# Attention stage: the transposed output is copied ahead of the keys, and TensorE turns it back just ahead of the next values product

## The diff under test

VectorE's `evac_o` moves ahead of `evac_k` in its round, and TensorE's `tr_o` moves from behind `s1` to behind `s2`, just ahead of `av`. The instructions, tiles, buffers and waits stay the same.

```diff
@@ VectorE, stage C, one round
                         gn, t1 = later(i, t, 1)
+                        if there(i - 1):
+                            evac_o(T - 4, t)
                         if there(gn):
                             evac_k(T + 1, t1)
-                        if there(i - 1):
-                            evac_o(T - 4, t)
                         if there(i):
                             maxima(T, p, t)
@@ TensorE, stage C, one round
                             tr_k(T + 1, p if t1 else 1 - p, t1, gn)
                         if there(i):
                             s1(T, t % 2, t)
-                        if there(i - 1):
-                            tr_o(T - 4, t % 2)
                         if there(gn) or there(gm):
                             wait(t_, c_qqT, T + 1)
...
                         if there(gs):
                             s2(T - 2, t % 2, ts)
+                        if there(i - 1):
+                            tr_o(T - 4, t % 2)
                         gm, tm = later(i, t, -3)
                         if there(gm):
                             if tm == 0:
                                 t_.wait_ge(c_vx, gm + 1)
                             av(T - 3, tm % 2, p if t == 3 else 1 - p, tm)
```

## What the kernel has to compute

```python
x = x + _L1_xattn_ref(_layernorm(x), ctx_1024, ctx_1024, 16)

def _L1_xattn_ref(q, k, v, num_heads):
    ...
    q = q * cos + rotate_half(q) * sin
    k = k * cos + rotate_half(k) * sin
    bias = alibi_slopes(nh)[:, None, None] * rel
    scores = jnp.einsum('bqhd,bkhd->bhqk', q, k) * scale + bias[None]
    attn = jax.nn.softmax(scores, axis=-1)
    out = jnp.einsum('bhqk,bkhd->bqhd', attn, v)
    return out.reshape(B, T, H)
```

## The kernel as it stood

| what | value |
|---|---|
| median of 3 runs (lowest to highest) | 720.18 us (718.13 to 720.97) |
| the profiled execution: its time, and the span of its trace | 720.69 us, 718.7 us |
| mean granted TensorE clock in that execution, share of full speed | 0.871 |
| busy share of the span: TensorE, VectorE, ScalarE, GpSimd | 72%, 76%, 71%, 60% |
| `evac_o` (L498): first and last start | 318.0 us, 569.8 us |
| one `evac_o` copy (L498), median of 64 | 413 ns |
| one `maxima` (L491), mean of 64 | 1220 ns |
| one query copy (L806), mean of 66 | 986 ns |
| one exponential (L811), mean of 64 | 1029 ns |

### One profiled run, no edit

How to read it: one execution, slowest core, us unless ns; L and a number is a source line. 1 busy time by engine, 2 the same in 40 slices (tenths; PEclk the granted TensorE clock), 3 DMA queues, 4 the chain that set the end, 5 groups by cost and what they waited for, 6 DMA issues and landing times. The chain is left out here.

```text
span 718.7 us, 24049 instructions
## 1 busy us (share of the span) xinstructions
PE 516.3 (72%) x8486; PEld 338.0 (47%) x8486; DVE 547.8 (76%) x1899; ACT 510.2 (71%) x876; POOL 427.8 (60%) x682
## 2 busy tenths in 40 slices
PE   2577759999999998576676666576667556665564
PEld 2466624444444444355555455454555334433343
DVE  5789857888787875578888588778887658787884
ACT  3256567686868775588878588858887377777775
POOL 5223215454544546787778588858882267777774
PEclk9679979999999999659999799979998856677777
DMA  9812120000000000000000000000000001111111
GB/s 264 267 46 73 30 59 1 1 1 1 0 0 0 0 0 1 16 17 18 18 19 18 18 18 22 29 4 17 4 4 3 3 0 31 31 29 29 40 33 44
DMA packets 33174, 21.76 MB, mean 30 GB/s; under 512 B 1729, under 2 KB 30913, under 8 KB 33090
## 3 DMA queue, kind: packets, MB, share of 16 engines
q1 hardware_dynamic: 31216, 19.50, 9.3%
q10 hardware_dynamic: 1874, 1.06, 0.5%
HBM read 16.36 MB, written 4.19 MB: 29 GB/s over the span
## 5 line engine op out<-in xcount | busy, mean ns | idle before, releaser
L937 PE MATMUL ps<-convT,vT 128*128 128x512 f16 x576 | 137.7, 385 | 1.3 <-ACT vT L732 1.3
L703 ACT ACTIVATE n<-X,nbias,rstd 128x128 f32 (+1 forms) x256 | 105.3, 485 | 47.0 <-POOL nbias L553 46.7
L431 DVE TENSOR_REDUCE habs<-h 128x1 f32<-128x512 f32 x128 | 85.6, 680 | 27.8 <-ACT h L743 21.2
L551 POOL TENSOR_TENSOR rstd<-veps,mhalf 128x4 f32<-128x4 f32 x64 | 64.9, 1014 | 68.7 <-DVE veps L362 58.0
L806 ACT COPY qqT<-ps 128x1024 f16<-128x1024 f16 (+1 forms) x66 | 65.1, 986 | 54.9 <-PE ps L985 54.9
L960 PE MATMUL ps<-wT,hqT 128*128 128x128 f16 x512 | 60.7, 253 | 53.1 <-ACT hqT L749 53.1
L483 DVE TENSOR_SCALAR kbd<-ps,tables 128x512 f16<-128x512 f16 x128 | 55.9, 478 | 53.4 <-PE ps L985 53.2
L584 POOL TENSOR_SCALAR hq<-h,hs 128x512 f16<-128x512 f32 x128 | 89.0, 696 | 10.0
L749 ACT ACTIVATE hqT<-ps 128x512 f16<-128x512 f16 x128 | 76.2, 595 | 19.3 <-PE ps L951 16.8
L937 PEld LDWEIGHTS ps<-convT,vT 128*128 128x128 f16 x576 | 53.0, 99 | 58.0 <-ACT vT L732 5.2
L960 PEld LDWEIGHTS ps<-wT,hqT 128*128 128x128 f16 x512 | 35.1, 110 | 94.2 <-ACT hqT L749 77.8
(11 more groups left out here) (108 smaller groups left out, 1217.0 us busy)
## 6 DMA issues: line engine op xcount, KB each, us to landing
ctxb<-in_ctx SPq DMA_DIRECT2D x32, 256.0 KB, 2.9
out<-X SPq DMA_DIRECT2D x16, 256.0 KB, 2.3
wall<-in_L_ffn_w ACTq DMA_DIRECT2D x4, 256.0 KB
qp<-in_operand_pads SPq DMA_DIRECT2D x8, 128.0 KB, 4.2
kp<-in_operand_pads SPq DMA_DIRECT2D x8, 128.0 KB, 3.3
X<-in_x SPq DMA_DIRECT2D x1, 512.0 KB, 5.2
tables<-in_rope_tables SPq DMA_DIRECT2D x1, 321.0 KB, 5.6
pad<-in_operand_pads SPq DMA_DIRECT2D x1, 288.0 KB, 17.0
```

The lines of the kernel that those rows point to most:

```text
L431: V.tensor_reduce(habs[:, t:t + 1], h[:, t, :], AX.X, ALU.max, apply_absolute_value=True).then_inc(w["h_chain"], 1)
L551: POOL.tensor_tensor(rstd[:, :], veps[:, :], mhalf[:, :], ALU.pow).then_inc(rstd_ready[s], 1)
L703: o = S.activation(n[:, p, t, :], xt_(i, t), ACT.Identity, bias=nbias[:, t:t + 1], scale=rstd[:, t:t + 1])
L937: T_.matmul(hid, vT[:, p, tap, vh, 2 * t:2 * t + 2, :].rearrange("p b q -> p (b q)"), convT[:, wh, tap, :], start=first_mm, stop=False)
```

## On the chip

Run time went down by 3.2%.

The changed kernel takes 696.28 us (median of 4; 695.47 to 696.96) against 719.32 us for the kernel before. The ratio is 0.9678, with a 95% interval of 0.9651 to 0.9704: 3.2% faster. The forecast was 701 us, between 689 and 713.

A forecast was written before the change was run, and what follows sets the result against it. The prediction took a 3.80 us loop of handoffs in the attention stage, with no engine full, to bound the kernel. Rounds falling to 3.5 us, 64 x 0.3 = 19 us, gave 701 us, range 689 to 713.

The forecast's parts named there:

- loop of handoffs: Attention stage: handoffs from one key transpose to the next set the round, 3.80 us, with about 1 us stopped at the output's turn.
- The sum: Attention stage: 64 rounds at 0.3 us less each give 19 us, all on the path.
- the 0.3: Attention stage: estimated fall of a round from 3.80 to 3.5 us, as not all of the 1.3 us can be kept.
- GpSimd's wait for ScalarE's cast of the queries: Attention stage: 28.1 us of GpSimd standing, named among the groups' own handoffs that keep part of the gain away.
- A loop of 2.5 us: Attention stage: queries transposed right behind the first scores, at 438.2 instead of 439.5, take 1.3 us off the loop.
- the late turn: TensorE in the attention stage: moving the output's turn takes it and both VectorE copies out of the loop, 1.3 us less.
- the early copy: VectorE in the attention stage: the output is copied ahead of the keys, in time in which VectorE idles; no separate size.
- The way to slower: VectorE: reciprocal waits for the late turn, next keys come late; 0.15 us more per round, 730 us; chance of slower 0.06.

## Review

### Why the prediction was right

**The main cause.** The kernel before was bound, in its attention stage, by a loop of handoffs and not by the work of an engine: keys' transpose, first scores, two VectorE copies (keys, then output), the output's turn, the queries' transpose, ScalarE's copy of the queries, and round again in about 3.80 us. TensorE stood 58.0 us in that stage for the copy of the output. The change takes the copies out of the loop, and 0.5 us of that wait is left; a group of four rounds fell from 15.45 to 14.23 us and the kernel from 719.32 to 696.28. The length of the loop counts, and not the wait by itself: with the copy alone moved ahead 9.5 us of the wait were left, with the turn alone moved 9.0, and each took the whole gain.

**The sum.** The prediction took 0.3 us off each of 64 rounds, 19 us, for 701 us. In the steady groups it is 1.22 us per four rounds, 0.305 a round, which is 19.5 us for 64. That it came so close is partly luck: the 0.3 was an estimate with the cause for stopping there left open, and no sum behind it. The remainder, up to the 23.5 us by which the spans of the two traces differ, came where the rounds are not steady. The additions to x, one per group, give the account: the first comes at 331.55 us in place of 333.72 (2.2 us), and from the first to the last of the 16 it is 215.44 us in place of 237.68, 22.2 us less. Of these, the two groups in which the program's loop repeats fell from 21.38 and 20.87 us to 18.51 and 18.65, 5.1 us together, about twice what two steady groups gave; the other 13 gave 17.1. About 0.9 us was given back between the last addition and the end. In the two repeating groups the mean granted clock of TensorE rose as well, from 0.76 and 0.75 to 0.82; why, and how much of their gain that is, was not tried.

**What stopped the gain.** The prediction cut the loop by 1.3 us, to 2.5, and then kept only 0.3 of it, for the work of VectorE, ScalarE and GpSimd and the handoffs between them. That was right in size but did not name the limit: it listed VectorE first, with 3.1 us of work a round, and named GpSimd's wait for ScalarE's cast of the queries among the handoffs. The limit is GpSimd's chain: its work in order, with that wait and one for the layer normalisation. A loop of 2.5 us is not seen: four rounds of the changed kernel, one after the other, take 3.46, 3.53, 4.38 and 2.85 us. With 0.73 us taken from GpSimd's work in each group (the low halves of the queries made for one tile of four), the changed kernel's group fell by 0.74, from 14.23 to 13.49 us, and the kernel from 696.28 to 685.27; with the same cut in the kernel before, the steady group stayed at 15.43 us, and the 3.4 us that this kernel gained lie outside its steady groups, in part where the pipeline fills. Busy time alone does not show the limit: in the group after the change VectorE is busy for 12.95 of 14.23 us and GpSimd for 12.70. The waits point to it: GpSimd's longest wait in that group is 0.58 us, VectorE's 1.04 and ScalarE's 1.52. The Trainium skill, in "Perfetto Trace Analysis", section "Identifying the Most-Contended Engine", says to take the engine with the highest occupancy as the one to improve first; by these busy times that would be VectorE, and the measurement decides for GpSimd.

**What the prediction credited to both moves.** It laid the gain on the late turn, with the early copy as what fills VectorE's idle time. With the copy alone moved ahead the kernel took 696.87 us (ratio 0.9669), with the turn alone moved 697.31 us (0.9678), with both 696.28 us (0.9678). Either is enough: in all three kernels the steady groups come 14.2 us apart, which is the 3.56 us a round that GpSimd's chain needs. The second move adds nothing that can be measured here; whether it would with a faster GpSimd was not tried.

**The way to slower.** The prediction feared that the reciprocal, which now waits for the late turn, would idle VectorE and delay the next keys, for 730 us. That wait did appear: in the attention stage VectorE stood 8.7 us at the reciprocal, where it was 1.6 us. With the copy alone moved, and the turn in its early place, the kernel is no faster, so the wait costs nothing measurable.

### What to carry to other kernels

When no engine is full, follow one round from an instruction to its next occurrence and add up the handoffs: a sum that equals the period is the likely limit, and an operation that nobody in that loop needs can be moved out on either engine. The gain then ends at the next chain, not at the shortened loop; look for it in the engine whose longest wait is shortest, as GpSimd's was here, and test it by making that engine's work a little lighter in both kernels. Where two moves serve the same end, time each alone before calling both needed.

### What the runs showed of the hardware

Where the stage's loop repeats, TensorE stands for about 4 us with no engine to wait for, in both kernels. The timeline of TensorE in the kernel after:

```profile
385.67 0.66 PE L1048 MATMUL ps<-pT,vx 128*32 128x64 f32 x32
390.46 0.58 PE L985 MATMUL ps<-pad,kp 128*128 128x128 f16 x4 [4.13 <-issue]
...
391.55 1.03 PE L985 MATMUL ps<-pad,qp 128*128 128x128 f16 x8
```

After it the same instructions run longer, 0.58 us for the keys' transpose and 1.03 us for the queries', where a steady round has 0.38 and 0.61, and the granted clock over that group is 0.82, where it is 1.00 in the steady group. At the other repeat the kernel after stands 4.28 us; the kernel before stands 3.95 and 3.65 us at the two. Such a group takes 18.51 us where a steady one takes 14.23, 4.28 more, which is about the time for which TensorE stands; no run took the idle time or the slower matmuls away, so what each of them costs is not shown.

The Trainium skill, in "Runtime: NRT & Kernel Launch", section "Instruction fetch mechanics", says that a taken branch to code outside the loaded window has to fetch it before it goes on. The 4.13 us at the loop's repeat agrees with that in place; no run here varied the loop to show it.
